# Transposing the next block's tiles between the products of this block, in a two-layer graph kernel

**Profile.** How to read it: one execution, slowest core, us unless ns; L and a number is a source line. 1 busy time by engine, 2 the same in 40 slices (tenths; PEclk the granted TensorE clock), 3 DMA queues, 4 the chain that set the end, 5 groups by cost and what they waited for, 6 DMA issues and landing times.

```text
span 348.7 us, 6502 instructions
## 1 busy us (share of the span) xinstructions
PE 337.7 (97%) x2460; PEld 320.3 (92%) x2460; DVE 274.5 (79%) x478; ACT 264.4 (76%) x364; POOL 58.7 (17%) x113
## 2 busy tenths in 40 slices
PE   8998999999999999999999999999999999999991
PEld 7898999999999999988989889999989899898991
DVE  3678988888888888776886778977579977688775
ACT  4768678888888883779998879988868997597630
POOL 1326232222322222220000002000003000020002
PEclk9999999999999999999999999999999999999997
DMA  7965333353375102312436761532303622111001
GB/s 231 373 241 227 121 122 123 121 160 125 127 121 180 78 1 105 139 60 84 158 20 194 75 137 62 180 123 75 107 0 113 190 90 93 63 61 60 2 9 51
DMA packets 13662, 40.14 MB, mean 115 GB/s; under 512 B 3392, under 2 KB 5568, under 8 KB 11968
## 3 DMA queue, kind: packets, MB, share of 16 engines
q1 hardware_dynamic: 13632, 39.74, 37.0%
HBM read 37.63 MB, written 2.11 MB: 114 GB/s over the span
## 4 chain that ended last, share of the span: by engine, by line
PE 69%; DVE 10%; DMA 8%; ACT 7%; issue 4%; POOL 1%; SPq 1%; POOLq 0%; ACTq 0%; DVEq 0%
PE e_acc L941 12%; PE e_acc L943 12%; PE e_acc L942 12%; PE agg L943 5%; PE agg L941 5%; PE agg L942 5%; PE agg L937 3%; PE e_acc L937 3%; DMA sl_scratch<-nodecols 3%; DVE e_lo L782 3%; PE g_out L941 2%; PE e_acc L992 2%; DMA sl_rows<-sl_scratch 2%; PE g_out L943 2%; PE g_out L942 2%
## 5 line engine op out<-in xcount | busy, mean ns | idle before, releaser
L943 PE MATMUL e_acc<-h_hi,e_lo 128*128 128x258 f32 x256 | 72.3, 282 | 0.0
L942 PE MATMUL e_acc<-h_lo,e_hi 128*128 128x258 f32 x256 | 72.2, 282 | 0.0
L941 PE MATMUL e_acc<-h_hi,e_hi 128*128 128x258 f32 x256 | 72.2, 282 | 0.0
L941 PE MATMUL e_acc<-x_hi,blk_hi 128*128 128x256 f32 x224 | 64.2, 286 | 0.0
L943 PE MATMUL e_acc<-x_hi,blk_lo 128*128 128x256 f32 x224 | 63.0, 281 | 0.0
L942 PE MATMUL e_acc<-x_lo,blk_hi 128*128 128x256 f32 x224 | 62.8, 280 | 0.0
L782 DVE TENSOR_TENSOR e_lo<-e,e_hi 128x1024 fp32r<-128x1024 f32 x32 | 39.2, 1224 | 19.8 <-ACT e_hi L523 19.6
L941 PE MATMUL agg<-ct_hi,x_hi 128*128 128x512 f32 x128 | 50.4, 393 | 0.0
L943 PE MATMUL agg<-ct_hi,x_lo 128*128 128x512 f32 x128 | 50.2, 392 | 0.0
L942 PE MATMUL agg<-ct_lo,x_hi 128*128 128x512 f32 x128 | 50.1, 391 | 0.0
L942 PEld LDWEIGHTS e_acc<-h_lo,e_hi 128*128 128x128 f32 x256 | 48.4, 189 | 1.1
(11 more groups left out here) (125 smaller groups left out, 655.0 us busy)
## 6 DMA issues: line engine op xcount, KB each, us to landing
c<-adj_t SPq DMA_DIRECT2D x32, 512.0 KB, 3.4
rows<-adj SPq DMA_DIRECT2D x13, 1024.0 KB, 4.8
x<-x SPq DMA_DIRECT2D x3, 512.0 KB, 6.2
rows<-adj_t SPq DMA_DIRECT2D x3, 512.0 KB, 5.6
out<-z SPq DMA_DIRECT2D x3, 512.0 KB, 3.3
rows<-adj SPq DMA_DIRECT2D x2, 512.0 KB, 5.7
sl_rows<-sl_scratch SPq DMA_DIRECT2D x4, 256.0 KB, 5.1
w_f<-w_cat SPq DMA_DIRECT2D x1, 520.0 KB, 6.6
```

The costliest lines, as they stand in the source:

```text
L941: nc.tensor.matmul(dst, hi, mv_hi, start=start, stop=False)
L942: nc.tensor.matmul(dst, hi, mv_lo, start=False, stop=False)
L943: return nc.tensor.matmul(dst, lo, mv_hi, start=False, stop=stop)
```

**Timings so far.**

| what | before |
|---|---|
| time, median of 3 | 350.8 us (350.71 to 351.02) |
| the profiled execution | 350.48 us, its span 348.7 us |
| PE (TensorE matmul) busy | 337.7 us, 97% of the span |
| DVE (VectorE) busy | 274.5 us, 79% |
| ACT (ScalarE) busy | 264.4 us, 76% |
| from one copy of the transposed `x1` (L418) to the next, from 55.91 to 131.51 us | 75.60 us in 9 rounds, 8.40 us each |

**Computes.**

```python
mask = adj > 0
head = mask / max(sqrt(sum(mask * mask, axis=-1)), EPS)     # one factor per row
inc  = adj + head
x1   = layernorm(x + (inc @ x) / sum(inc, axis=-1))
```

**Modification.** In `inc_product` TensorE now issues one transpose of the next block's half after the three matmuls of each tile, instead of eight in a row behind the product. The incidence half of block b + 1 has to be ready after the first three matmuls, so two orders change as well. On ScalarE `positives(b + 2)` stands right behind `signs(b + 2)`, ahead of the split of the next half. On VectorE the first half of the incidence of block b + 2 is built at the end of iteration b (before, at the start of iteration b + 1), ahead of `turned_x1_lo`. In the first round (b = 2) TensorE keeps the old order. The amount of work is the same.

```diff
--- before.py
+++ after.py
@@ -475,11 +475,12 @@
                     split_hi(b, 1)
                     if b + 2 < NB:
                         signs(b + 2)
+                        positives(b + 2)
                 x1_to_hi(b - 2)
                 split_hi(b + 1, 0)
                 h_to_hi(b - 2)
-                if b + 2 < NB:
-                    positives(b + 2)
+                if b == 2:
+                    positives(4)
                 turned_x1_hi(b - 1)
 
             def cols_hi(m):
@@ -753,7 +754,6 @@
             turned_x1_lo(0)
             for b in range(2, L):
                 if b > 2:
-                    build_inc(b + 1, 0)
                     split_lo(b, 1)
                 build_inc(b + 1, 1)
                 if b > 2:
@@ -765,6 +765,8 @@
                 split_lo(b + 1, 0)
                 normed(b - 1)
                 h_rest(b - 2)
+                if b + 2 < NB:
+                    build_inc(b + 2, 0)
                 turned_x1_lo(b - 1)
 
             def cols_lo(m):
@@ -997,15 +999,23 @@
                     if q == NQ - 1 and kind == "hl":
                         last.then_inc(acc_done, 1)
 
-            def inc_product(b, i):
+            def inc_product(b, i, turned_next=False):
+
                 pe.wait_ge(lo_done, through(b, i))
                 if i == 0:
                     pe.wait_ge(y_done, b - 1)
                 for t in range(tiles_of(i).start, tiles_of(i).stop):
                     last = three(acc[b % 2][:, 0:D], blk_hi[:, t, :], blk_lo[:, t, :], x_hi[:, t, 0:D], x_lo[:, t, 0:D],
                                  t == 0, t == NB - 1)
-                if i == 1:
-                    last.then_inc(acc_done, 1)
+                    if t == NB - 1:
+                        last.then_inc(acc_done, 1)
+                    if turned_next:
+                        k = t - tiles_of(i).start
+                        if k == 0:
+                            pe.wait_ge(inc_done, through(b + 1, i))
+                        last = nc.tensor.transpose(turned[i][:, k * P:(k + 1) * P], inc[:, t * P:(t + 1) * P], ident[:, :])
+                        if t == tiles_of(i).stop - 1:
+                            last.then_inc(turn_done, 1)
 
             def score_weights():
                 pe.wait_ge(wt_in, 16)
@@ -1031,14 +1041,15 @@
             direct_products(1, 2)
             direct_products(1, 3)
             for b in range(2, L):
-                inc_product(b, 0)
+                inc_product(b, 0, b > 2)
                 if b == 2:
                     turn_x1(0)
-                turn(b + 1, 0)
+                    turn(3, 0)
                 project_h(b - 2)
-                inc_product(b, 1)
+                inc_product(b, 1, b > 2)
                 turn_x1(b - 1)
-                turn(b + 1, 1)
+                if b == 2:
+                    turn(3, 1)
 
             def agg_pair(m):
                 g, kp = m // PG, m % PG
```

**Estimate beforehand.** The prediction took TensorE to bound the loop at 8.40 us a round, with nothing saved there; waits of about 0.5 us a round over 12 rounds add 6 us, giving 356.8 us, between 351.8 and 361.5.

**After the run.** New time over old: 1.020, so slower.

The changed kernel took 357.66 us (median of 4, 357.19 to 358.22), against 350.75 us for the kernel before (350.51 to 351.02). The ratio is 1.020, with a 95% interval of 1.0188 to 1.0213: it is slower by 6.9 us. The span of the profiled execution grew by the same, from 348.7 to 355.6 us.

What follows compares the result with a forecast made beforehand.

Steps and rivals of the forecast that it cites:

- TensorE sets the pace and has no gaps to fill: In the loop: TensorE's rounds take 8.40 us with matmuls following without a gap, so the change removes nothing there.
- A transpose between matmuls costs what it costs in a row: On TensorE: a transpose costs 0.11 us in a row of eight and about the same between matmuls.
- The strongest way to the other side: On TensorE: transposes between matmuls cost half of 0.11 us, giving back 10.6 us, about 346 us; chance of faster 0.10.
- The count becomes part of the chain to the normed block: ScalarE's count, about 2.0 us, precedes the split; copy of turned x1 to normed block goes from 6.79 to about 7.7 us.
- TensorE waits 1.1 us for the first half, in every second round: First incidence half ready about 9.8 us after the copy, wanted at 8.6 to 8.7; TensorE waits about 1.1 us.
- the sum: Chain from the copy of the turned x1 through normed block and VectorE's build: first half ready about 9.8 us after it.
- 12 rounds at 0.5 us give 6 us: Over the loop: the wait in every second round averages about 0.5 us a round, 6 us in 12 rounds.

**Why the prediction was right.**

The main cause of the loss of 6.9 us is that TensorE waits for work of ScalarE and VectorE that the new orders made late: for the first half of the next incidence, by 0.81 us in every second round. The change put ScalarE's count of 1.9 us ahead of the split of the next half, and TensorE wanted that first half three matmuls after the transposes of x1. With this count cut to 256 of its 2048 columns and nothing else altered, the changed kernel took 352.82 us, a ratio of 1.0038 to the kernel before, where the change as it was had 1.020. In the kernel before the same cut moved nothing (351.16 us, 0.9992). The forecast had this mechanism; that its total came so close is in part luck, as the last point shows.

- TensorE sets the pace and has no gaps to fill: held. Before, its rounds took 8.40 us each without a wait, so transposes put elsewhere had nothing to win.
- A transpose between matmuls costs what it costs in a row: held nearly. With half of the transposes between the matmuls and all other orders as before, a round grew by 0.034 us, 0.004 us a transpose. For 16 transposes in 12 rounds that would be an estimated 0.8 us, which the prediction had left out. The strongest way to the other side, that a transpose between matmuls would cost half, did not happen: it cost 0.117 us, against 0.11 in a row. The Trainium skill ("TensorE: Matmul & The Clock Gate", LDWEIGHTS) puts the load of a stationary operand at its columns divided by 1.2, in ns; for 128 columns that makes an estimated 107 ns. In a row of eight the loads follow one another at 0.11 us in the trace, close to that, though each is recorded as 0.14 us long; that the load sets the cost of a transpose, no run here shows.
- The count becomes part of the chain to the normed block, which grows from 6.79 to about 7.7 us: held. It measured 7.52 us (from the copy of the turned, that is transposed, x1 at 103.18 to the normed block at 110.70). With TensorE's old order kept, and the count and the build of the incidence in their new places, the kernel still took 359.33 us, as the same chain then made the transposes of x1 late in every round of 9.05 us.
- TensorE waits 1.1 us for the first half, in every second round: the mechanism held and the size was too large. The wait was 0.81 us (111.95 to 112.76). The half was ready 9.52 us after the copy, where the sum gave 9.8, and TensorE wanted it 8.77 us after the copy, where the sum gave 8.6 to 8.7. At the start of the short rounds the wait was not quite nothing: there the transpose stands 0.19 us behind the matmul ahead of it (103.22 to 103.41) instead of 0.12.
- 12 rounds at 0.5 us give 6 us: close, at 356.8 us forecast and 357.66 measured, but the parts fit less well than the total. Five waits of 0.81 us in eleven rounds, and one of 0.54 us in the round ahead of them, make 4.6 us of the 6.9. The other 2.3 us stand in no term of the sum: 0.27 us was there before the first changed instruction, and 2.0 us are spread over the rounds, an estimated 0.8 of them by the dearer transposes; the rest was not separated. The waits came out 1.4 us smaller than summed up, and the terms left out made up for that and a little more.

That a long and a short round take turns follows from when the first half is ready and when TensorE wants it. The chain through ScalarE and VectorE takes the same time from every copy of the turned x1: 9.53 us from 93.82 to 103.35, and 9.52 from 103.18 to 112.70. TensorE wants the half about 0.17 us after the next copy. After a long round of 9.36 us that is at 103.34, just when the half is ready. After a short one of 8.60 us it is at 111.95, and the half comes too late. That wait makes the next round long again.

**What to carry to other kernels.**

Before moving operations between others on a saturated engine, look for the gap they are to fill; if the rows follow one another without one, the move can win only what the operation costs less in its new place, and here it cost no less. An operation that is free where its engine idles is not free one place earlier in the list: add up the chain that runs through the new place, across the engines and back to the one that sets the pace, and compare it with the length of a round. Here a round was 8.40 us, TensorE wanted the half 8.8 us after the copy that the chain starts from, and the chain took 9.5 us.

**What the runs showed of the hardware that was not expected.**

A transpose of 128 x 128 in float32 costs a little more between matmuls of 256 columns than in a row of eight, about 0.117 us against 0.11 (0.004 us more by the length of a round), although it streams half as many columns as the matmuls around it, which are 0.118 us apart. The granted clock stayed at 0.994 to 0.996 of full speed (the level of 2.4 GHz) in the profiled executions of all six kernels, also with the waits of 0.8 us in every second round.
